# One decoder layer on eight cores: a weight load held back, and twelve spare matmuls where TensorE waits

**Profiler page.** How to read it: one execution, slowest core, us unless ns; L and a number is a source line. 1 busy time by engine, 2 the same in 40 slices (tenths; PEclk the granted TensorE clock), 3 DMA queues, 4 the chain that set the end, 5 groups by cost and what they waited for, 6 DMA issues and landing times.

```text
span 419.0 us, 7232 instructions; the slowest of 8 cores (412.1 to 419.6 us)
## 1 busy us (share of the span) xinstructions
PE 380.9 (91%) x2692; PEld 326.9 (78%) x2692; DVE 265.2 (63%) x513; ACT 222.0 (53%) x410; POOL 126.4 (30%) x160
## 2 busy tenths in 40 slices
PE   2778998898989897988999999999999999999995
PEld 1666877665767675767899898998998989989894
DVE  4665755577664754266766767568676686676734
ACT  3433537553534444432783855938559377394750
POOL 8942513563122000001034061250510614306430
PEclk9999999987975868566899999999999999999998
DMA  6886473505502000202303222233023230330001
GB/s 171 240 156 138 107 164 109 161 11 104 139 11 60 10 2 12 77 26 91 107 16 114 100 62 63 92 108 108 14 100 102 100 105 9 116 101 2 2 0 39
DMA packets 17466, 34.01 MB, mean 81 GB/s; under 512 B 7632, under 2 KB 11960, under 8 KB 15256
## 3 DMA queue, kind: packets, MB, share of 16 engines
q1 hardware_dynamic: 16920, 32.74, 28.1%
q0 software_dynamic: 512, 0.82, 0.7%
HBM read 23.63 MB, written 0.41 MB: 57 GB/s over the span
## 4 chain that ended last, share of the span: by engine, by line
PE 53%; DVE 1%; issue 0%
PE ex_p_e L1631 22%; PE ex_p_h L1616 21%; PE ex_p_c L1647 3%; PE ex_p_l L1579 2%; PE ex_p_x L1597 2%; PE ex_p_l L1597 2%; PE ex_p_l L1587 1%; PE ex_p_c L1567 0%; DVE ex_y L1742 0%; PE ex_p_c L1641 0%; DVE x_all L1749 0%; DVE ex_eo L1738 0%; DVE ex_inv L1747 0%
## 5 line engine op out<-in xcount | busy, mean ns | idle before, releaser
L1616 PE MATMUL ex_p_h<-ex_slots_hi,w_store 128*128 128x512 f32 x256 | 80.3, 395 | 0.0
L1631 PE MATMUL ex_p_e<-ex_w_hi,ex_h_hi 128*128 128x256 f32 x256 | 72.4, 283 | 0.0
L1631 PE MATMUL ex_p_e<-ex_w_hi,ex_h_lo 128*128 128x256 f32 x256 | 71.9, 281 | 0.0
L1631 PE MATMUL ex_p_e<-ex_w_lo,ex_h_hi 128*128 128x256 f32 x256 | 71.8, 280 | 0.0
L1714 DVE TENSOR_TENSOR ex_h_lo<-ex_h,ex_h_hi 128x512 fp32r<-128x512 f32 x64 | 43.3, 697 | 22.4 <-ACT ex_h_hi L1823 22.4
L1616 PEld LDWEIGHTS ex_p_h<-ex_slots_hi,w_store 128*128 128x128 f32 x256 | 48.0, 190 | 9.4
L1822 ACT ACTIVATE ex_h<-ex_p_h,b 128x512 f32<-128x512 f32 x64 | 44.2, 691 | 20.3 <-PE ex_p_h L1616 15.0
L1616 PE MATMUL ex_p_h<-ex_slots_lo,w_store 128*128 128x512 f32 x128 | 50.2, 392 | 0.0
L1631 PEld LDWEIGHTS ex_p_e<-ex_w_hi,ex_h_hi 128*128 128x128 f32 x256 | 48.3, 189 | 0.4
L1631 PEld LDWEIGHTS ex_p_e<-ex_w_hi,ex_h_lo 128*128 128x128 f32 x256 | 48.2, 188 | 0.3
L1631 PEld LDWEIGHTS ex_p_e<-ex_w_lo,ex_h_hi 128*128 128x128 f32 x256 | 48.3, 189 | 0.0
(11 more groups left out here) (281 smaller groups left out, 837.1 us busy)
## 6 DMA issues: line engine op xcount, KB each, us to landing
w_raw<-in_ffn_w_dram SPq DMA_DIRECT2D x16, 1024.0 KB, 4.8
qm_hi<-c_q_hi SPq DMA_DIRECT2D x16, 100.0 KB, 2.5
shared<-in_ctx_t_dram SPq DMA_DIRECT2D x4, 362.0 KB, 5.1
k_store<-c_k SPq DMA_DIRECT2D x8, 181.0 KB, 3.9
b<-in_ffn_b_dram SPq DMA_DIRECT2D x8, 128.0 KB, 2.9
w_raw<-in_ffn_slots_dram SPq DMA_DIRECT2D x1, 1024.0 KB, 5.1
qm_hi<-s_q_hi SPq DMA_DIRECT2D x16, 50.0 KB, 2.6
qm_lo<-s_q_lo SPq DMA_DIRECT2D x16, 50.0 KB, 2.0
```

The lines of the kernel that those rows point to most:

```text
L1616: mm = pe.matmul(p_h[m % 3][:, 0:R], w[:, c, cols], a[:, c, :], start=n == 0, stop=n == 3 * DC - 1)
L1631: mm = pe.matmul(p_e[b % 2][:, 0:D], a[:, m, rows], w[:, m, :], start=m == 0 and n == 0, stop=m == HC - 1 and n == 2)
```

**Starting point.**

| what | value |
|---|---|
| median of 3 runs | 425.85 us (422.35 to 425.9) |
| the profiled execution: its own time, span of its slowest core (core 3) | 421.7 us, 419.6 us |
| spans of the cores | 412.1 to 419.6 us (3 and 4: 419.6 and 419.0; 0, 1, 2, 6: 412.1 to 412.8) |
| mean granted TensorE clock of the cores | 0.908 (core 3) to 0.947 |
| TensorE busy, core 3, whole span | 380.9 us (91%) |
| from 220 us to 419 us: TensorE busy, granted clock | 194.80 us of 199.00, 1.00 |
| granted clock of core 3, 60 to 100, 100 to 140, 150 to 160, 165 to 180, 185 to 190 us | 0.95, 0.71, 0.79, 0.50, 1.00 |
| granted clock of core 3, 186 to 193 us | 0.92 |
| granted clock of core 0, 175 to 180, 180 to 183, 183 to 192, 195 to 198 us | 1.00, 0.80, 0.50, 0.93 |
| second weights' load (L535) on core 3: issued, bytes | 76.88 us, 1 MB |
| low parts' placing (L1415), row 0, core 3: issued | from 75.75 us, 4 DMAs; to landing of all such: 2.1 / 2.4 / 5.7 us (min, median, max) |
| last maximum (L93) on core 3 | starts 191.70 us, takes 1.22 us |
| VectorE on core 3 at the start of the second block | 2.29 us for the first weights' low part from 193.31, then twice 0.75 us for the slots' low parts, the last from 197.76 |

**Reference program.**

```python
def reference(x, ctx, ...):                      # x (32, 100, 256), ctx (32, 361, 256), f32
    x = x + attn(layernorm(x), Wq, Wk, Wv, Wo)                     # causal, 16 heads of 16, rotary
    x = x + xattn(layernorm(x), ctx, ctx, Wq, bq, Wk, bk, Wv, bv, Wo, bo)   # 16 heads of 16
    return x + ffn(x, ...)

def ffn(x, norm_gamma, slot_norm_gamma, slot_embeds, w1, b1, w2, b2):   # E, S = 8, 128; hidden 1024
    xn = rmsnorm(x, norm_gamma)
    sn = rmsnorm(slot_embeds, slot_norm_gamma)
    logits = einsum('bnd,esd->bnes', xn, sn)
    dispatch = softmax(logits, axis=1)                             # over the tokens
    combine = softmax(logits.reshape(b, n, e * s), axis=-1)        # over the slots
    slots = einsum('bnd,bnes->besd', xn, dispatch)
    h = gelu(einsum('besd,edh->besh', slots, w1) + b1)
    eo = einsum('besh,ehd->besd', h, w2) + b2
    return einsum('bmd,bnm->bnd', eo.reshape(b, e * s, D), combine)
```

**Change tried.** Ahead of the load of the second weights SyncE also waits until the 4 DMAs of the low parts of row 0 have landed. And in the last row's routing, TensorE runs 5 spare matmuls of 512 columns before it waits for the normalised tokens, 3 before it waits for their split transposes, and 4 after the last transpose, before the end of the block. They multiply the high parts of the slots' transposes by themselves (128 rows, 128 by 512) into the bank `p_o`; nothing reads the products.

```diff
                 if b == 1:
                     sp.wait_ge(w_left, W_Q)
+                    sp.wait_ge(c_q_lo_placed[0], 4 * 16)
                     sp.dma_start(first["w2_raw"][:], p["w2"][0]).then_inc(first["w2_in"], 16)
...
+            def spare_products(n):
+                for _ in range(n):
+                    pe.matmul(p_o[:], snT_hi[:, 0, 0:P], snT_hi[:, 0, 0:512], start=True, stop=True)
+
             def transpose_xn(b):
+                if b == B - 1:
+                    spare_products(5)
                 pe.wait_ge(xn_ready, b + 1)
...
             def first_logits(b):
-
+                if b == B - 1:
+                    spare_products(3)
                 pe.wait_ge(xnT_left, b + 1)
                 pe.wait_ge(xnT_rounded, b + 1)
...
                 pe.transpose(p_q[0:S, AT_T:AT_T + P], dispatch[:, b, :], ident[:]).then_inc(firstT_made, 1)
+                if b == B - 1:
+                    spare_products(4)
```

**Forecast.** TensorE was taken to bound the kernel, waiting or running slowly at both places of the change. 425.85 us less 1.5 (load) and 3.0 (spare matmuls) gave 421.35, rounded to 421.4 us, range 416.5 to 426.0.

**After the run.** Change in run time: -1.6%.

The changed kernel takes 418.35 us (median of 4 runs, 416.32 to 419.59) against 425.25 us: a ratio of 0.9841, with a 95% interval of 0.9805 to 0.9876, or 6.8 us less (425.25 x 0.0159). The profiled execution took 416.32 us.

What follows compares the result with a forecast made beforehand.

Steps and rivals of the forecast that it cites:

- filled waits keep the clock: End of the first block: if TensorE stays busy with dense work through its waits, the clock stays up, not 0.50.
- the spare matmuls save 3.0 us: Second block's opening and behind: clock kept up gives 1.4 us plus 1.8 us; some falls back, 3.0 us taken.
- the load gives 1.5 us: First cross-attention scores: of their 1.8 us wait for the queries' low parts, holding the load back saves 1.5 us.
- 4.5 us come off in all: Whole kernel: 425.85 - 1.5 - 3.0 = 421.35 us, rounded to 421.4; faster by over 1% with 0.50.
- the load's sharing of the DMA engines makes the low parts late: Ahead of the first cross-attention scores: the low parts' last DMAs share engines with the 1 MB load; wait 1.8 us.
- the slowest core depends on earlier clock drops: Earlier clock drops: cores differ by 7 us, and an earlier start after the first wait may shift them either way.
- The way to the other side: First block's end: clock already half or falls; twelve matmuls 1.9 us late, unlucky phase, 428 us; slower by over 1% 0.07.

**Why the prediction was right, and where its sizes were off.**

**Main cause.** The kernel gains 6.8 us of 425.25 (ratio 0.9841) from two separate things. One is TensorE's clock over the three waits at the end of the first block. Before, it fell from 1.00 to 0.50 (2.4 to 1.2 GHz) there on every core, and the stretch from the last row's transpose to layer 1's first matmul took 12.6 us on the two slowest cores and 13.8 us on the others; after, the clock is 1.00 on every core and the stretch 10.15 us: 2.4 to 3.6 us less. The spare matmuls alone, without the other part, gave the same 10.15 us on all eight cores. The second is the 1 MB load of the second weights: with it alone held back the kernel took 421.2 us against 424.8, ratio 0.9917 (0.9875 to 0.996). On the slowest core the two are of like size: three kernels with the load held back whose clock still fell came to ratios of 0.9917 to 0.9919, and the clock kept up brings that to 0.9841, about 3.3 us more (0.0077 of 425).

**That filled waits keep the clock: right.** With the same twelve matmuls in the same places but 64 columns in place of 512, the clock was 0.50 in the opening, the stretch 13.8 us and the time that of the held load alone (ratio 0.9918). So it is TensorE's work through the waits that counts, not an order or an instruction. The Trainium skill ("TensorE: Matmul & The Clock Gate", Part 1: The HAM clock gate) puts it so that "the default state is throttled, and activity releases the throttle". The traces agree in so far as the clock was 1.00 with the waits filled and 0.50 with them open; but before, in the opening, TensorE was busy for 5.25 of 5.50 us and the clock stayed at 0.50.

**That the spare matmuls save 3.0 us: right in the sum and near in the parts.** The forecast was 1.4 us in the opening, since the logits then wait for VectorE, 1.8 us behind it, less 0.1 us of cost and something for clock drops elsewhere. On the slowest core the opening up to the first logits took 5.32 us before (193.25 to 198.57) and 3.73 us after (191.36 to 195.09), 1.6 us less; from there to layer 1 2.16 us became 1.20, and from layer 1 to the end 218.8 (the two slowest cores) became 218.2, together 1.6 us. The cost is 0.14 us: the block ends 5.22 us behind the transpose where those two cores needed 5.08. That makes 3.0 us. The new wait is there, 0.83 us for the slots' low parts. On the six cores whose clock had fallen earlier the same sum is 3.9 us, which the forecast, read from the slowest core, does not have.

**That the load gives 1.5 us: too small.** This is the term that was mis-sized. The step read one core's wait, 1.8 us on the slowest core, where the eight cores waited 1.5 to 4.1 us, mean 2.9. Held back, the time from the low parts' first issue to the first score is 6.5 us on all cores against 7.1 to 9.8 before, so 2.0 us less on the mean core (0.6 to 3.3); the other 0.9 us of the wait turned into one for the self-attention's last maximum, as the forecast had allowed for. The kernel gained 3.5 us by it (1.7 to 5.3), the mean core 3.3 us. The 2.0 us lie within; the rest is open. One hint is on record: in the executions whose slowest core took under 424 us, the granted clock, as a mean of the eight cores, was 0.926 before (24 executions) and 0.932 both with the load alone held back and with the 64-column matmuls (9 each), although the clock fell at the end of the first block in all three. So the earlier start may also have moved the clock drops ahead of that, as the forecast had said it might, either way. No run isolates this.

**That 4.5 us come off in all: low.** 421.4 us was forecast, 418.35 measured, inside the range. The 3.0 us of the clock and the 2.0 us of the shorter wait make 5.0 of the 6.8 us; the other 1.8 us belong to no step that was forecast or shown.

**That the load's sharing of the DMA engines makes the low parts late: the load is the cause; that it is the engines is argued.** With the load issued one row later the first row's wait was gone, and row 1's low parts were waited for instead, 1.8 to 4.4 us, with a ratio of 1.0035: the wait follows the load. The Trainium skill ("DMA: Bandwidth & Descriptors", Queues, rings and completion order) has each DMA engine go round between the queues it has work for. The trace agrees in so far as the low parts, on GpSimd's queue, land in up to 5.7 us beside the load on SyncE's queue and in up to 3.0 us without it on the slowest core.

**That the slowest core depends on earlier clock drops: right, and it may hide part of the gain.** Cross-attention takes 92 to 108 us on different cores of the eight kernels, and 10 to 13 us more on one core than on another of the same execution; its mean, 98.0 before and 97.4 after, is not moved by the change. In the kernel before the two cores that arrive last are the ones that lost least at the end: 12.57 against 13.8 us. So the spare matmuls alone gave the mean core 4.1 us but the slowest only 2.0, and the measured ratio of that kernel, 0.9966 (0.9924 to 1.0008), would alone have looked like nothing. The two lengths explain 1.2 us of that gap; the rest can be chance.

**The way to the other side did not come about.** It had the clock at half when the waits come, and 428 us. Its terms, 1.9 us late and 2 us by unlucky drops net of the load, give 429.8 us from 425.85, not 428, and either lies above the forecast's own range of up to 426.0. No core of the changed kernel showed it. With the five spare matmuls of the first wait left out the clock was at half by the last wait on six cores: the last four spare matmuls took 2.06 us in place of 1.17 and held up the block's end by 1.7 us (6.9 against 5.2). Even there the kernel gained, since the clock was up again for the opening (5.0 to 5.3 us against 7.48).

**All three waits?** With only the first wait filled the clock fell behind it and the opening stayed at 7.48 us, ratio 0.9919, as with no spare matmul. With only the two later ones filled most of the gain was there, 10.1 us on two cores and 12.0 to 12.2 on six, ratio 0.9871 (0.9792 to 0.9951). The intervals do not part that from all twelve; the stretches do.

**What to carry to other kernels.**

Where several short waits stand in a row ahead of a stretch that TensorE bounds, compare the granted clock on both sides of them: if it falls there, wide matmuls whose result nobody reads, sized to end inside each wait at full clock, may keep it; here that was worth 3.0 to 3.9 us on a core for a cost of 0.14 us. Don't put a large load directly behind small transfers that the next stage waits for; hold it until they have landed, and check the next row too before moving it later. With eight cores read a stretch on all of them: the slowest core's time is the largest of eight sums, and a part that every core gains can show up there by half (2.0 of 4.1 us in one comparison here).

**What the runs showed that I had not expected.**

- The clock fell on all eight cores of the kernel before over waits of which none was longer than about 1.9 us: on core 0 within 0.7 us behind one wait of 1.89 us, on core 3 behind waits of 1.57, 1.01 and 0.43 us with matmuls between. With 64-column matmuls put in, which left waits of 1.42, 0.73 and 0.68 us on core 0, it fell too; with 0.70, 0.29, 0.42 and 0.30 us left (core 1 of the changed kernel) it did not.
- Matmuls that leave the clock at half need not bring it down: on core 3 before, the opening of the second block kept TensorE busy for 5.25 of 5.50 us at 0.50. Once up, the clock stayed up through the same matmuls.
- The end of the first block has two sharply separate lengths before, 6.30 and 5.08 us, according to when the clock falls: 0.6 to 0.9 us behind the last row's transpose on six cores, 3.6 us behind it on the two slowest. What sets the two apart is what came before: on the two slowest the clock had been at 0.50 until 3.2 us ahead of that transpose, on the six it had been at 1.00 for about 13 us. With the first wait left open and the later two filled, it was again exactly the two cores of this kind (1 and 3) whose clock did not fall at all.
